# Feature products in two lanes of 64 rows, and evictions spread over three engines

## The edit

Every product over the 192 features (`wq`, `wk`, `wcv`, `wo`, `wi`) contracts three blocks of 64 rows instead of two of 96. Features of the first half of the tokens lie in partitions 0 to 63, those of the second half in 64 to 127; the weights are loaded into both lanes. Products of the two halves alternate and write two banks. The turning of `x`, the context and the middle state becomes an ordinary product with the identity into two groups of 64 columns. `bank_free` becomes three counters, one for each bank, and a name for each job gives its place in the ring. ScalarE now evicts the turned features, the MLP's hidden rows and the sums of values (`copy_out`); GpSimd combines the moments, normalises the rows and places `v`. The scaling of a span's sums on VectorE is split into three pieces at later places. `x_in` shares a buffer with `c_tok`, and its load is issued later. Some jobs move to other places.

```diff
-CTX_TURNED_AT, MID_TURNED_AT = 4, 16
-PROJ_AT = {6: 0, 8: 1, 9: 2}
-HIDDEN_AT = dict(zip((18, 19, 20, 21, 24, 25, 26, 27, 32, 33, 34, 35), range(2 * FM)))
+CTX_TURNED_AT, MID_TURNED_AT = 4, 14
+PROJ_AT = {6: 0, 8: 1}
+PROJ_TILES = ((0, 1), (2,))
+HIDDEN_AT = {18: 0, 22: 1, 26: 2, 28: 3, 32: 4, 34: 5}
...
-MLP_OUT_AT = {40 + 4 * i: i for i in range(T)}
+MLP_OUT_AT = {40: 0, 44: 1, 46: 2, 50: 3, 52: 4, 58: 5}
...
-QUERY_AT = {12: 0, 13: 1, 14: 2, 15: 3}
-KEY_AT = {22: 0, 23: 1, 28: 2, 29: 3}
-CV_AT = {GELU_AT: range(T)}
+QUERY_AT = {12: 0, 16: 1}
+KEY_AT = {20: 0, 24: 1}
+CV_AT = {GELU_AT: range(T // 2)}
...
-        bank_free = sem("bank_free")
+        bank_free = [sem(f"bank_free{i}") for i in range(BANKS)]
...
-            def take(ring):
-
-                bank, use = ring.take()
-                pe.wait_ge(bank_free, use)
-                return bank
...
+            def take(*name):
+
+                i = JOB[name]
+                assert i >= done.count
+                if i >= BANKS:
+                    pe.wait_ge(bank_free[i % BANKS], i // BANKS)
+                return i % BANKS
+
+            def turn_features(name, n, src):
+
+                for c in range(DC):
+                    bank = take(name, n, c)
+                    for t in range(3):
+                        for half in range(2):
+                            last = mm(job_ps[half * LANE:(half + 1) * LANE, bank, t * P:(t + 1) * P],
+                                      src[:, half * 3 + t, c * LANE:(c + 1) * LANE], ident[0:P, 0:P])
+                    done.add(last)
...
+            def both_lanes(names, product, parts=1):
+
+                banks = [take(*name) for name in names]
+                for i in range(parts):
+                    for c in range(DC):
+                        for half in range(2):
+                            last = product(i, c, half, slice(half * LANE, (half + 1) * LANE), banks[half])
+                            if i == parts - 1 and c == DC - 1:
+                                done.add(last)
...
+            def mlp_in(n, m):
+
+                both_lanes([("hid", n, 2 * m + half) for half in range(2)], lambda i, c, half, lane, bank: mm(
+                    job_ps[:, bank, 0:HALF], wi[lane, c, m * 128:(m + 1) * 128], featT[lane, c, :], c == 0, c == DC - 1))
...
         @block.scalar
         def _(act):
+            def copy_turned(name, n, dst, scale=1.0, bias=0.0):
+
+                for c in range(DC):
+                    bank = full(act, name, n, c)
+                    nc.scalar.activation(dst[:, c, :], job_ps[:, bank, 0:HALF], ACT.Identity,
...
+            def take_hidden(n, i):
+                m, half = divmod(i, 2)
+                bank = full(act, "hid", n, i)
+                nc.scalar.activation(hid[:, m, half * HALF:(half + 1) * HALF], job_ps[:, bank, 0:HALF], ACT.Identity,
+                                     bias=bi_col[:, m:m + 1]).then_inc(bank_free[bank], 1)
...
+            def copy_out(span):
+
+                act.wait_ge(pv_done, T * (span + 1))
+                if span:
+                    full(act, "out", span - 1)
+                nc.scalar.activation(o_sb[:], out_ps[:, 0:HALF], ACT.Identity).then_inc(o_copied, 1)
...
+            def norm_rows(stats_ready, normed, n):
+
+                gp.wait_ge(stats_ready, T * (n + 1))
+                order.add(nc.gpsimd.tensor_tensor(mean_gap[:], stats[:, :, 1], stats[:, :, 4], ALU.subtract))
...
+                after(nc.gpsimd.tensor_tensor(rstd[:], rstd[:], minus_half[:, 0:T], ALU.pow))
+                for t in range(T):
+                    nc.gpsimd.tensor_scalar(x1[:, t, :], x1[:, t, :], mean_var[:, t, 0:1], rstd[:, t:t + 1],
+                                            ALU.subtract, ALU.mult).then_inc(normed, 1)
+
+            def place_v(n, g):
+
+                for t in range(T):
+                    freed(gp, "cv", n, t)
+                if n:
+                    gp.wait_ge(pv_done, (n - 1) * STEP_TILES + KINDS_SLOTS + (g + 1) * 2 * T)
+                    freed(gp, "out", (n - 1) * STEP_SPANS + 2 * g + 1)
```

More of the change, by code:

```diff
@@ L377, with projection_names @@
-JOBS_THROUGH = list(itertools.accumulate((jobs_at(n, at) for n in range(STEPS) for at in range(STEP_TILES)),
-                                         initial=FIRST_JOBS))[1:]
-N_PROJ, N_MLP, N_NORM = 8, 10, 2
+def projection_names(n, at):
+    names = [("x", n, c) for c in range(DC) if at == X_TURNED_AT]
+    names += [("q", n, 2 * QUERY_AT[at] + half) for half in range(2) if at in QUERY_AT]
+    names += [("k", n, 2 * KEY_AT[at] + half) for half in range(2) if at in KEY_AT]
+    names += [("cv", n, t + 3 * half) for t in CV_AT.get(at, ()) for half in range(2)]
+    return names + [("c", n, i) for i in range(4) if at == C_TURNED_AT]
@@ new lines, in tail_names, with job_names @@
+def tail_names(n, at):
+    names = [("ctx", n, c) for c in range(DC) if at == CTX_TURNED_AT]
+    names += [("proj", n, PROJ_AT[at], half) for half in range(2) if at in PROJ_AT]
+    names += [("mid", n, c) for c in range(DC) if at == MID_TURNED_AT]
+    names += [("hid", n, 2 * HIDDEN_AT[at] + half) for half in range(2) if at in HIDDEN_AT]
+    return names + [("mlp", n, MLP_OUT_AT[at]) for _ in range(at in MLP_OUT_AT)]
+def job_names():
+    for at in range(STEP_TILES):
+        yield from projection_names(0, at)
+    for at in range(MAX_FROM, STEP_TILES):
+        yield from (("max", 0, max_slot(at), lane) for lane in range(2))
+    for n in range(STEPS):
+        for first in range(0, STEP_TILES, 2):
+            for at in (first, first + 1):
+                if max_step(n, at) < STEPS:
+                    yield from (("max", max_step(n, at), max_slot(at), lane) for lane in range(2))
+            for at in (first, first + 1):
+                if at in MAX_TURNED_AT:
+                    yield from (("turn", n, MAX_TURNED_AT[at], half) for half in range(2))
+                if at % T == 2 and n * STEP_SPANS + at // T:
+                    yield "out", n * STEP_SPANS + at // T - 1
+                if n:
+                    yield from tail_names(n - 1, at)
+                if n + 1 < STEPS:
+                    yield from projection_names(n + 1, at)
+    yield "out", STEPS * STEP_SPANS - 1
+    for at in range(STEP_TILES):
+        yield from tail_names(STEPS - 1, at)
@@ L380 @@
+BANKS = 3
+JOB = {name: i for i, name in enumerate(job_names())}
+N_PROJ, N_MLP, N_NORM = 2 * 4 + 4, 2 * 4 + 6, 2
 N_STACK = 2 * 2 * len(Q_PARTS)
 N_MAX = 2 * PARTS
-def jobs_through(n, at):
-    return JOBS_THROUGH[n * STEP_TILES + at // 2 * 2 + 1]
+START_OPS = 5
 def layers(nc, w, parts_d, state_d):
@@ L581, in _ @@
                 load_c(g)
-            sp.wait_ge(bank_free, PRO_JOBS + BANK_CREDIT)
+            for i in range(4):
+                freed(sp, "c", 0, i)
             load_input(1)
@@ L615, in _ @@
                         load_c(g)
-                sp.wait_ge(bank_free, jobs_through(n, max(MLP_OUT_AT)) + BANK_CREDIT)
+                if n + 2 < STEPS:
+                    for i in range(4):
+                        freed(sp, "c", n + 1, i)
+                    if n + 2 >= B:
+                        sp.wait_ge(x_stored, 16 * (n + 2 - B + 1))
+                    load_input(n + 2)
+                if n:
+                    for t in range(T):
+                        freed(sp, "mlp", n - 1, t)
                 load_residual(n)
@@ L649, in settled @@
[L649 to L667, removed]
+            done = Tally(bank_full)
@@ new lines, in turn_operand @@
+            def turn_operand(n, src):
+                for i in range(4):
+                    m, half = divmod(i, 2)
+                    bank = take("c", n, i)
+                    for t in range(3):
+                        last = nc.tensor.transpose(job_ps[0:DM, bank, t * P:(t + 1) * P],
+                                                   src[:, half * 3 + t, m * DM:(m + 1) * DM], ident[0:P, 0:P])
+                    done.add(last)
[3 more added lines that the diff above has]
+                    for c in range(DC):
+                        for half in range(2):
+                            last = product(i, c, half, slice(half * LANE, (half + 1) * LANE), banks[half])
+                            if i == parts - 1 and c == DC - 1:
+                                done.add(last)
@@ new lines, in project_cv, with project_t @@
+            def project_cv(n, t):
+                both_lanes([("cv", n, t + 3 * half) for half in range(2)], lambda i, c, half, lane, bank: mm(
+                    job_ps[0:P, bank, 0:2 * D], xT[lane, c, t * P:(t + 1) * P], wcv[lane, c, :], c == 0, c == DC - 1))
+            def project_t(name, n, weights, m):
+                both_lanes([(name, n, 2 * m + half) for half in range(2)], lambda i, c, half, lane, bank: mm(
+                    job_ps[0:DM, bank, 0:HALF], weights[lane, c, m * DM:(m + 1) * DM], xT[lane, c, :], c == 0, c == DC - 1))
@@ L704, in values, with turn_out, maxima @@
                 last.then_inc(pv_done, 1)
```

(202 more changed lines are left out.)

392 lines of the change are left out of this document (136 added, 256 removed).

## What the kernel has to compute

```python
q, k, v, c = (heads(x @ W[i] + b[i]) for W, b in ((Wq, bq), (Wk, bk), (Wv, bv), (Wc, bc)))
cn = jnp.linalg.norm(c, axis=-1, keepdims=True)
s1 = 1.0 - jnp.einsum('bhld,bhrd->bhlr', c, c) / (cn * jnp.swapaxes(cn, -1, -2)) + eye
s2 = jnp.einsum('bhld,bhrd->bhlr', q, k) * scale
p = 0.5 * softmax(s1) + 0.5 * softmax(s2)
ctx = jnp.einsum('bhlr,bhrd->bhld', p, v)
attn_out = layer_norm(ctx @ Wo[i] + bo[i] + x, g1[i], b1[i])
h = gelu(attn_out @ Wi[i] + bi[i])
x = layer_norm(h @ Wo2[i] + bo2[i] + attn_out, g2[i], b2[i])
```

## Baseline

| | |
|---|---|
| median of 3 runs | 6750.79 us (6736.48 to 6785.5) |
| the profiled execution | 6735.64 us, span 6733.9 us |
| TensorE busy, all of the span | 6015.3 us (89%) |
| VectorE busy | 4669.1 us (69%) |
| ScalarE busy | 3529.6 us (52%) |
| GpSimd busy | 1527.3 us (23%) |
| products with `wi` (MLP in) on TensorE | 517.2 us |
| products with `wcv` on TensorE | 256.2 us |
| row maxima on VectorE | 2211.8 us |

### One profiled run, no edit

One profiled execution on the slowest core, in us unless ns is written; L12 is line 12 of the kernel. 1 busy time (PEld: TensorE's weight loads), 2 busy tenths in 40 slices (PEclk: granted clock), 3 DMA queues, 4 the chain that ended last, 5 costly groups with the idle time before them and its releaser, 6 DMA issues. The chain is left out here.

```text
span 6733.9 us, 111808 instructions
## 1 busy us (share of the span) xinstructions
PE 6015.3 (89%) x43101; PEld 3267.7 (49%) x43101; DVE 4669.1 (69%) x10951; ACT 3529.6 (52%) x4744; POOL 1527.3 (23%) x647
## 2 busy tenths in 40 slices
PE   0499999999999999999999999999999999998798
PEld 0244554445545455445545555555444555554466
DVE  7677777777777777777767777777777777775444
ACT  0165555555556555555555666555555556566010
POOL 3212222122222222222222222222122222221100
PEclk9899999999999999999999999999999999999667
DMA  3533223233333322333333332223333333321111
GB/s 114 121 67 70 48 50 68 64 69 66 71 75 71 62 53 54 66 70 69 67 75 70 65 71 58 56 59 67 64 78 64 71 67 67 71 52 23 32 30 33
DMA packets 205104, 432.48 MB, mean 64 GB/s; under 512 B 54077, under 2 KB 74757, under 8 KB 204469
## 3 DMA queue, kind: packets, MB, share of 16 engines
q1 hardware_dynamic: 201525, 419.29, 29.6%
q0 software_dynamic: 3072, 6.30, 0.3%
HBM read 284.18 MB, written 139.02 MB: 63 GB/s over the span
## 5 line engine op out<-in xcount | busy, mean ns | idle before, releaser
L871 ACT ACTIVATE la_prob<-la_score 120x720 f32<-120x720 f32 x4608 | 3280.8, 771 | 2511.9 <-PE la_score L631 2503.8
L993 DVE TENSOR_REDUCE la_neg_max<-la_job 120x1 f32<-120x360 f32 (+1 forms) x4608 | 2211.8, 523 | 684.2 <-PE la_job L631 678.3
L631 PE MATMUL la_out<-la_prob,la_v_aug 120*32 120x360 f32 (+1 forms) x18432 | 1663.2, 479 | 0.6 <-ACT la_prob L871 0.6
L631 PE MATMUL la_score<-la_q_stack,la_k_stack 50*120 50x360 f32 x4608 | 929.4, 388 | 102.3 <-ACT la_prob L871 80.2
L631 PE MATMUL la_job<-la_k_stack,la_q_stack 48*120 48x360 f32 x4608 | 928.3, 342 | 65.6 <-DVE la_maxT L1011 25.8
L631 PE MATMUL la_score<-la_c_stack,la_d_stack 48*120 48x360 f32 x4608 | 945.8, 386 | 45.1 <-ACT la_prob L871 37.7
L631 PEld LDWEIGHTS la_out<-la_prob,la_v_aug 120*32 120x32 f32 (+1 forms) x18432 | 486.1, 110 | 660.1 <-issue 558.2
L631 PEld LDWEIGHTS la_score<-la_c_stack,la_d_stack 48*120 48x120 f32 x4608 | 447.8, 180 | 635.1 <-ACT la_prob L871 420.5
L631 PEld LDWEIGHTS la_score<-la_q_stack,la_k_stack 50*120 50x120 f32 x4608 | 428.7, 178 | 659.8 <-ACT la_prob L871 561.7
L1190 POOL TENSOR_TENSOR la_part<-la_opT,la_part 96x1440 fp32r<-96x1440 f32 x96 | 312.3, 3253 | 1897.0 <-DVE la_part L923 1897.0
L631 PEld LDWEIGHTS la_job<-la_k_stack,la_q_stack 48*120 48x120 f32 x4608 | 533.0, 181 | 168.6 <-DVE la_maxT L1011 45.3
(11 more groups left out here) (167 smaller groups left out, 5510.3 us busy)
## 6 DMA issues: line engine op xcount, KB each, us to landing
parts_scratch<-la_part SPq DMA_DIRECT2D x192, 540.0 KB, 5.5
la_q_stack<-parts_scratch SPq DMA_DIRECT2D x576, 90.0 KB, 3.3
la_k_stack<-parts_scratch SPq DMA_DIRECT2D x576, 90.0 KB, 4.0
la_c_stack<-parts_scratch SPq DMA_DIRECT2D x576, 90.0 KB, 4.6
la_d_stack<-parts_scratch SPq DMA_DIRECT2D x576, 90.0 KB, 5.2
la_x_in<-state_scratch SPq DMA_DIRECT2D x32, 540.0 KB, 4.6
la_resid<-state_scratch SPq DMA_DIRECT2D x32, 540.0 KB, 9.0
state_scratch<-la_x SPq DMA_DIRECT2D x32, 540.0 KB, 9.8
```

The lines of the kernel that those rows point to most:

```text
L631: return nc.tensor.matmul(out, a, b, start=start, stop=stop)
L871: nc.scalar.activation(prob[:, at % 3, 2 * pair:2 * pair + 2, :], score_ps[0:P, 2 * pair:2 * pair + 2, 0:HALF], ACT.Exp, scale=-1.0 if at ...
L993: nc.vector.tensor_reduce(neg_max[:, g, half, at:at + 1], keys, AX.XY, ALU.max, negate=True).then_inc(bank_free, 1)
```

## A guess before measuring

The prediction took TensorE to bound the kernel: 215 us saved on products and 30 us net on evictions make 245 us, so 6505 us, range 6330 to 6720.

## Timing with the edit

The kernel now needs 1.2% more time.

The changed kernel takes 6827.73 us (median of 4 runs, 6813.9 to 6846.67) against 6743.64 us for the kernel before (a fourth run was added to the three above): ratio 1.0117, 95% interval 1.0063 to 1.0171. It is 1.2% slower.

A forecast was written before the change was run, and what follows sets the result against it.

The forecast's parts named there:

- What TensorE is spared: Products over the features in the layers: paired lanes save TensorE net 37 us per 1000, some 215 us over 5900 us.
- loss of 5 us per 1000 for the turning: Turning the features by ordinary products: two records in place of one, side by side, costing TensorE 5 us per 1000.
- a short stall each time: At paired products: both halves finish together and occupy two of three banks, giving back 10 us per 1000.
- the strongest way to the other side: Each of 15 paired products a step stalls TensorE 1.2 us, 570 us, about 7075 us; slower by over 1%: 0.11.
- The relief from moved evictions: Waits for a job bank: VectorE loses about a sixth of its work, sparing 15 of 64 idle us per 1000.
- ScalarE had room: ScalarE in the layers: 33 more evictions per step add some 65 us per 1000, to about 65% busy.

## Looking back

### Why the prediction was wrong

The prediction was 6505 us, faster; the kernel takes 6828 us, slower by 1.2%.

**The main cause** is that a product in two lanes asks for two of the three job banks (the PSUM buffers that products and row maxima share in a ring) at the same moment. TensorE waits about 0.5 us in front of it for VectorE to clear a maximum, and 0.3 to 0.4 us behind it for the first half's eviction. A round of two tiles with such a product takes 5.87 us, against 5.35 before. With nothing changed but the moment at which the second bank is taken, the kernel took 6568 us, ratio 0.9773 to the kernel before. Adding to the old kernel only that both halves take their banks at once and alternate by block made it 193 us slower.

**What TensorE is spared: right in kind.** The forecast was some 215 us less of TensorE's work in the layers. Its busy time in the layers fell by 238 us, but 77 of these stay when the lanes alone are taken out, so by this count the lanes spare about 160. By groups of instructions over the whole span, the products with `wq`, `wk`, `wcv`, `wo` and `wi` cost 997 us where they cost 1269, and turning the features cost 226 us where it cost 188: 234 us less. The two lanes overlap nearly fully (174 ns a record, about half of the 335 before), and the forecast's loss of 5 us per 1000 for the turning, some 30 us, was close to the 38 measured.

**The step that failed** is "both halves of a paired product now finish together and occupy two of three banks, a short stall each time; I give 10 back", that is 10 us per 1000, some 60 in all. Measured, it is 411 us: TensorE stands 351 us in the layers with the lanes alone taken out, and 762 us with them. The waits show where. Against the kernel before, those for the banks of such products and of the maxima beside them grew by 117 (maxima) + 62 (the evictions of `v`) + 58 (hidden rows) + 44 (operands of q and k) = 281 us from 300 to 6200 us. The prediction had named this stall, 1.2 us for each of 15 products or 570 us in all, as the strongest way to the other side. The 411 us, 0.86 us for each product, are much nearer to that than to the 60 of its sum, but it was taken for the unlikely case. The profile before held the evidence: a reduction of a maximum takes 523 ns, two of them are issued just ahead of each product, and the ring has three banks. Following the ring bank by bank through one round of the timeline shows which eviction the second bank would wait for. An average idle share does not show it.

**The relief from moved evictions: right in kind, too small.** The forecast gave 15 us per 1000 to shorter waits, some 90 us in all. With the lanes taken out and all else of the change kept, the kernel took 6582 us against 6728, a gain of 146 us. In the layers 70 us of it are idle time, about what was forecast; 77 us are shorter busy time, which the forecast did not have. That run has the new places and the three counters as well, so how much each part gives stays open.

**ScalarE had room: right.** The forecast was about 65% busy; from 3000 to 4000 us it was 648.5 us of 1000. The waits for exponentials went from 115 to 126 us. With ScalarE's evictions given back to VectorE and the lanes kept, the kernel took 6839 us: no better, so they are not the cause.

The Trainium skill has both halves of this. The page "TensorEngine Tiling (Array Packing)" of the Trainium skill says under "PSUM Bottleneck" that "Tiling speeds up TensorE but not PSUM evacuation"; the trace agrees, with 174 ns a record beside 190 us of waits for the maxima's evictions. The same page of the Trainium skill says under "Gotcha 1: PSUM Pressure" that different row tiles write to different banks; the kernel does so, and each pair of lanes held two of three. The page "Trainium Kernel Development and Optimization" of the Trainium skill notes under "Best Practices" that consistent bubbles can mean that SBUF or PSUM ran out; the half microsecond in front of 367 jobs (190 us) is such a bubble.

Whether the lanes would pay with a fourth job bank wasn't tried. With three banks no order that was tried made them pay: with the second bank taken later the kernel took 6568 us, and without lanes 6582.

### What to carry to other kernels

When two products are made to run side by side, count the buffers that they hold at the same moment, and walk the ring through one round of the timeline: what is each wait for, and how long ago was that eviction started. A faster producer gains nothing while it waits for the same consumer. Take each buffer at the first instruction that writes it, and let results that share a ring end one after the other.

### What the hardware showed beside it

A shorter wait can hide in busy time: with the second bank of a two-lane product taken later, the trace shows no wait in front of the product, but its records cost 217 ns instead of 174, since one lane runs alone for the first 0.6 us. Busy time can also fall while a kernel gets slower: with both banks taken at once TensorE was busy 5389 us in the layers and they took 6150 us; with the second taken later, 5496 and 5885.

ScalarE evicts a 128x360 block with a bias in 557 ns, where VectorE took 593. GpSimd normalises a 120x192 row block in 1016 ns, where VectorE took 372; from 300 to 6200 us no wait of TensorE for it is listed, but in the tail of the last step TensorE waits 11.26 us for the normalised rows, where it had waited 6.34 us.
